# q, k and v as plain fp32 products in a one-core macaron block (expert layer, attention, expert layer)

## The chip, the core and the metric

The kernel runs on one core of a Trainium2 chip. The core has a matrix engine (TensorE; PE in the profile, and PEld for its loads of stationary operands), a vector engine (VectorE, DVE), a scalar engine (ScalarE, ACT), GpSimd (POOL) and a queue for transfers (SyncE, SP). They run side by side and wait for each other through semaphores. The metric is the device time of the kernel in microseconds (us), the median of its runs.

## The reference

All in fp32. x has 16 sequences of 256 rows of 128. An expert layer picks one of eight experts for each row; it is computed twice and stands before and after the attention. The attention, cut to what matters:

```python
x = x + 0.5 * ffn(layernorm(x))
x = x + attention(layernorm(x), Wq, Wk, Wv, Wo)      # 16 heads of 64
x = x + 0.5 * ffn(layernorm(x))

# attention
q = (x @ Wq).reshape(B, T, 16, 64).transpose(0, 2, 1, 3)   # x: 16 x 256 x 128, Wq: 128 x 1024
k = (x @ Wk).reshape(B, T, 16, 64).transpose(0, 2, 1, 3)
v = (x @ Wv).reshape(B, T, 16, 64).transpose(0, 2, 1, 3)
q, k = rope(q), rope(k)
attn = softmax(q @ k.T / 8)
out = (attn @ v) @ Wo
```

## The kernel before, in words

The first expert layer groups the rows by expert through DRAM and multiplies them in 48 tiles; the second does the same. Between them stands the attention, a loop over the 16 sequences ("batches" below). Batches 1 to 4 and 5 to 14 are two runs of a hardware loop, the first and the last batch are written out. The order of every engine's work is written by hand.

A batch has two halves of eight heads, a half has four slots of two heads: half 0 and half 1 below. In each slot TensorE (`pe_slot`) makes the scores of two heads, transposes the exponentials E of the slot before in two groups of four (`pe_turn_e`, through the one bank 4, which ScalarE must copy out between the groups), and multiplies the transposed E by V for the slot before that (`pe_pv`). Between these stands the preparation of the next half: six projections (products 0 to 5: q for the two row tiles, k for the two, v for the two), the turning of the rotated q and k (`pe_turn_qk`), and in half 0 the product with Wo (`pe_wo`). In half 0 the projections 0 to 3 of the next half stand in the first two slots (0 at the end of the first, 1 between the two groups of transposes of the second, 2 after the second group, 3 after V), 4 and 5 one after the other at the end of the fourth slot, and then the transposes of the next batch's x. In half 1 projections 0 to 3 stand alike, 4 and 5 in the third slot around the second group of transposes.

VectorE takes the maxima of the scores, rotates q and k out of banks 6 and 7 (two multiplications, L1055 and L1058, whose sum GpSimd makes, L1181), scales half of E, and adds. ScalarE makes the exponentials and copies transposed E, V and x's transpose out of the banks.

A projection (`pe_project`, L782 to L788) multiplies a 128x128 piece of x's transpose by 128x512 of a weight. Its operands are split in a high part, rounded to fp32r (the format that TensorE takes in a shorter product), and the low rest, and three products are summed in one bank: high by high, high by low, low by high. The split of x's transpose is made once a batch, by ScalarE (`act_x_hi`, L960) and then VectorE (`dve_x_lo`, L1045), and TensorE waits for the second before the next transposes into bank 4. The weights are split once, by GpSimd in the first expert layer (L726 to L731).

Of the kernel before, what the change touches and what calls it, by code (L numbers as in the profile page):

```python
# [26 lines left out]
P = 128  # L27
# [58 lines left out]
def macaron_kernel(nc, x, wq, wk, wv, wo, wr, br, w1, b1, w2, b2, consts, out):  # L86
# [9 lines left out]
    with ExitStack() as ctx:  # L96
# [22 lines left out]
        w_hi = sb("w_hi", [P, 6, 512], F32R)  # L119
        w_lo = sb("w_lo", [P, 6, 512], F32R)  # L120
# [27 lines left out]
        xT_hi = sb("xT_hi", [P, SEQ], F32R)  # L148
        xT_lo = sb("xT_lo", [P, SEQ], F32R)
        rot_u = sb("rot_u", [P, 2, 512])  # L150
        rot_w = sb("rot_w", [P, 2, 512])
        rot = w_raw[:, 0:2 * QT, :].rearrange("p (k t) c -> p k t c", k=2)
# [10 lines left out]
        ET_even = sb("ET", [P, 2, QT * SEQ])  # L163
        ET = (ET_even[:, :, :], w_raw[:, 2 * QT:2 * QT + 2, :])
# [21 lines left out]
        w_hi_set = sem("w_hi_set")  # L186
        w_lo_set = sem("w_lo_set")
# [55 lines left out]
        xT_hi_set = sem("xT_hi_set")  # L243
        xT_lo_set = sem("xT_lo_set")
# [472 lines left out]
        def ffn_gpsimd(pool, s, n):  # L717
# [7 lines left out]
            if n == 0:  # L725

                pool.wait_ge(attn_w_in, 16 * 7)
                pool.tensor_copy(w_hi[:, :, :], w_raw[:, :, :]).then_inc(w_hi_set, 1)
                pool.wait_ge(w_hi_set, 1)
                pool.tensor_tensor(w_lo[:, :, :], w_raw[:, :, :], w_hi[:, :, :].bitcast(F32),  # L730
                                   ALU.subtract).then_inc(w_lo_set, 1)  # L731
# [51 lines left out]
        def pe_project(pe, half, m, at):  # L783
            kind, t = m // QT, m % QT
            for a, (xs, ws) in enumerate(((xT_hi, w_hi), (xT_hi, w_lo), (xT_lo, w_hi))):
                mm = pe.matmul(bank[at][:, :], xs[:, t * P:(t + 1) * P], ws[:, 2 * kind + half, :],  # L786
                               start=(a == 0), stop=(a == 2))
            mm.then_inc(proj_mm, 1)  # L788
# [29 lines left out]
        def pe_pv(pe, b, g):  # L818
            half, j = g // PAIRS, g % PAIRS
            pe.wait_ge(et_set, HEADS * b + 2 * g + 2)  # L820
            if j == 0:
                pe.wait_ge(v_set, 4 * b + 2 * half + 2)
            wait(pe, ot_set, NP * b + g)
            for kt in range(QT):
                for x in range(2):
                    i = 2 * j + x
                    mm = pe.matmul(bank[PV_BANK][HEAD * x:HEAD * x + HEAD, 0:SEQ], V[:, half, kt, i * HEAD:(i + 1) * HEAD],  # L827
                                   ET[g % 2][:, x, kt * SEQ:(kt + 1) * SEQ], start=(kt == 0), stop=(kt == QT - 1))
            mm.then_inc(pv_mm, 1)
# [7 lines left out]
        def pe_slot(pe, b, half, s, first, last):  # L837
# [5 lines left out]
            if s == 0 and half == 1 and not last:  # L843
                pe.wait_ge(xT_lo_set, b + 2)
# [53 lines left out]
            if s == 0 and prep:  # L898
                pe.wait_ge(xT_lo_set, b + half + 1)
# [24 lines left out]
        def attention_tensor(pe):  # L924
            pe.wait_ge(w_lo_set, 1)
            pe_turn_x(pe, 0, first=True)
            pe.wait_ge(xT_lo_set, 1)
# [32 lines left out]
        def act_x_hi(act, b):  # L960
            act.wait_ge(xT_mm, b + 1)
            act.activation(xT_hi[:, :], bank[T_BANK][:, 0:SEQ], ACT.Copy).then_inc(xT_hi_set, 1)
# [7 lines left out]
        def act_et(act, b, g, x):  # L970
            act.wait_ge(et_mm, HEADS * b + 2 * g + x + 1)
            wait(act, pv_mm, NP * b + g - 1)
            act.activation(ET[g % 2][:, x, :], bank[T_BANK][:, :], ACT.Copy).then_inc(et_set, 1)  # L973
# [11 lines left out]
        def act_batch(act, b, first=False, last=False):  # L985
            for half in range(2):
                for s in range(PAIRS):
# [15 lines left out]
                    if s == 3 and half == 0:  # L1003
                        act_v(act, tau, 1, 0, 6)
                        act_v(act, tau, 1, 1, 7)
                        if not last:
                            act_x_hi(act, b + 1)
# [5 lines left out]
        def attention_scalar(act):  # L1013
            act_x_hi(act, 0)
# [29 lines left out]

        def dve_x_lo(dve, b):  # L1045
            dve.wait_ge(xT_hi_set, b + 1)
            dve.tensor_tensor(xT_lo[:, :], bank[T_BANK][:, 0:SEQ], xT_hi[:, :].bitcast(F32),
                              ALU.subtract).then_inc(xT_lo_set, 1)
# [55 lines left out]
        def dve_slot(dve, b, half, s, first, last, rest):  # L1104
# [25 lines left out]
            elif s == 3 and half == 0:  # L1130
                if not first:
                    dve_measure(dve, b - 1)
                if not last:
                    dve_x_lo(dve, b + 1)
# [17 lines left out]
        def attention_vector(dve):  # L1152
            dve_xn(dve, 0, first=True)
            dve_x_lo(dve, 0)
# [51 lines left out]
        def attention_gpsimd(pool):  # L1206
            pool.wait_ge(w_lo_set, 1)
# [114 lines left out]
```

## Time and profile before

| | us |
|---|---|
| median of three runs | 1105.23 |
| lowest, highest | 1103.8, 1111.07 |
| profiled execution, its own time | 1110.59 |
| its span | 1108.8 |
| TensorE busy (loads of stationary operands) | 969.4 (711.3) |
| VectorE, ScalarE, GpSimd busy | 851.2, 561.0, 554.2 |
| the three products of a projection, L786, 192 times each | 94.1, 77.1, 76.9 |

The span is the profiled part of the execution. Busy times overlap between engines, and within TensorE too: its matmuls are pipelined, so the start of one to the start of the next tells more than their lengths. The expert layers take up to about 172 us and from about 960 us on, the attention lies between. Batches 6 to 14 take the same time each.

### The profile page before, as it was taken

How to read it: one execution, taken by the hardware profiler on the slowest of the kernel's cores; microseconds unless marked ns; L12 is line 12 of the kernel's file. 1: busy time of each engine (PE TensorE's matmuls, PEld its weight loads, DVE VectorE, ACT ScalarE, POOL GpSimd, SP SyncE). 2: the span in 40 equal slices, each digit the busy share in tenths (PEclk: the TensorE clock that was granted, in tenths of full speed). 3: DMA queues.
4: the chain of work that ended last, by engine and by line, in shares of the span. 5: the costliest groups of instructions: out<-in, count | busy, mean ns of one | idle time of the engine just before them, and what ended most of it. 6: DMA issues, size and time to landing. Idle time of an engine off the chain costs nothing.

```text
span 1108.8 us, 23871 instructions
## 1 busy us (share of the span) xinstructions
PE 969.4 (87%) x6449; PEld 711.3 (64%) x6450; DVE 851.2 (77%) x2176; ACT 561.0 (51%) x1719; POOL 554.2 (50%) x526
## 2 busy tenths in 40 slices
PE   3479997789999998999999999999999996679984
PEld 3469985566666665665666666666666564669873
DVE  7557797888888987788877888878878873567775
ACT  1223333566666665666566566565656664223321
POOL 0571414875555654546555565555655551460372
PEclk9679998999999998999999999999999996679997
DMA  9832321000000000000000000000000000032224
GB/s 232 254 94 63 89 56 22 20 11 1 0 0 0 1 0 0 1 0 0 0 0 0 0 0 0 0 0 0 0 0 0 0 1 1 29 84 66 67 77 136
DMA packets 52966, 36.16 MB, mean 33 GB/s; under 512 B 8736, under 2 KB 47680, under 8 KB 52928
## 3 DMA queue, kind: packets, MB, share of 16 engines
q1 hardware_dynamic: 48576, 26.80, 9.5%
q0 software_dynamic: 4352, 8.94, 2.6%
q8 instruction: 13, 0.21, 0.1%
q14 instruction: 25, 0.20, 0.1%
HBM read 19.95 MB, written 15.77 MB: 32 GB/s over the span
## 4 chain that ended last, share of the span: by engine, by line
PE 60%; DVE 15%; ACT 9%; issue 9%; POOL 5%; DMA 2%; DVEq 1%; ACTq 0%; SPq 0%; POOLq 0%
PE bank L814 10%; PE bank L827 9%; PE bank L786 8%; PE bank L805 8%; PE bank L368 5%; PE bank L833 5%; PE bank L347 5%; ACT E L980 4%; PE bank L357 3%; PE bank L794 3%; ACT ET L973 2%; DVE negmax L1072 2%; DVE rot_u L1055 2%; DVE E L1082 2%; DVE rot_w L1058 2%
## 5 line engine op out<-in xcount | busy, mean ns | idle before, releaser
L1188 POOL TENSOR_SCALAR E<-E,recip 128x256 f32<-128x256 f32 x256 | 248.3, 979 | 242.1 <-DVE recip L1078 242.1
L980 ACT ACTIVATE E<-bank,negmax 128x256 f32<-128x256 f32 x512 | 234.7, 477 | 11.7 <-DVE negmax L1072 10.0
L1181 POOL TENSOR_TENSOR w_raw<-rot_u,rot_w 128x512 f32<-128x512 f32 x128 | 163.4, 1279 | 115.5 <-DVE rot_w L1058 113.0
L814 PE MATMUL bank<-con,E 128*128 128x128 f32 x1024 | 168.7, 288 | 36.0 <-ACT w_raw L973 15.1
L1072 DVE TENSOR_REDUCE negmax<-bank 128x2 f32<-128x512 f32 x256 | 164.0, 681 | 34.1 <-PE bank L805 32.0
L814 PEld LDWEIGHTS bank<-con,E 128*128 128x128 f32 x1024 | 109.8, 142 | 113.5 <-issue 36.7
L1082 DVE TENSOR_SCALAR E<-E,recip 128x256 f32<-128x256 f32 x256 | 150.0, 627 | 4.5
L805 PE MATMUL bank<-qk 64*128 64x256 f32 x1024 | 145.2, 402 | 0.3 <-DVE qk L1065 0.3
L639 DVE TENSOR_SCALAR shared<-bank,b_col 128x128 f32<-128x128 f32 x384 | 108.2, 344 | 38.1 <-PE bank L357 33.9
L973 ACT ACTIVATE w_raw<-bank 128x512 f32<-128x512 f32 x128 | 77.5, 605 | 113.5 <-PE bank L814 113.5
L973 ACT ACTIVATE ET<-bank 128x512 f32<-128x512 f32 x128 | 77.7, 607 | 107.8 <-PE bank L814 107.8
L465 ACT ACTIVATE shared<-bank 128x512 f32<-128x512 f32 x96 | 57.3, 597 | 132.8 <-PE bank L347 131.4
L805 PEld LDWEIGHTS bank<-qk 64*128 64x128 f32 x1024 | 88.2, 186 | 50.5 <-issue 37.7
L1065 DVE COPY qk<-bank 128x512 f32<-128x512 f32 x128 | 87.4, 687 | 33.6 <-PE bank L794 33.6
L368 PE MATMUL bank<-W,shared 128*128 x768 | 102.7, 277 | 6.7 <-DVE shared L639 6.3
L786 PE MATMUL bank<-w_hi,xT_hi 128*128 128x512 f32 x192 | 94.1, 490 | 16.6 <-DVE rot_w L1058 14.4
L980 ACT ACTIVATION_READ_ACCUMULATOR E<-bank,negmax 128x1 f32 x512 | 108.1, 211 | 0.0
L723 POOL DMA_INDIRECT grouped_x<-XN,place x64 | 64.4, 1007 | 83.3 <-DVE place L599 64.7
L368 PEld LDWEIGHTS bank<-W,shared 128*128 128x128 f32 x768 | 93.3, 192 | 9.3 <-issue 9.2
L1055 DVE TENSOR_TENSOR rot_u<-bank,con 128x512 f32<-128x512 f32 x128 | 87.1, 681 | 11.5 <-PE bank L786 11.3
L752 POOL DMA_INDIRECT XN<-grouped_y,place x48 | 46.4, 966 | 88.5 <-DMA grouped_y<-Y 75.6
L1058 DVE TENSOR_TENSOR rot_w<-bank,con 128x512 f32<-128x512 f32 x128 | 86.6, 677 | 0.0
(112 smaller groups left out, 1571.8 us busy)
## 6 DMA issues: line engine op xcount, KB each, us to landing
grouped_y<-Y SPq DMA_DIRECT2D x72, 64.0 KB, 1.6
XG<-grouped_x SPq DMA_DIRECT2D x48, 64.5 KB
XG<-grouped_x SPq DMA_DIRECT2D x48, 64.0 KB
X<-in_x SPq DMA_DIRECT2D x4, 512.0 KB, 6.9
out<-X SPq DMA_DIRECT2D x8, 256.0 KB, 4.3
grouped_x<-blank SPq DMA_DIRECT2D x1, 1548.0 KB, 20.3
grouped_x<-blank SPq DMA_DIRECT2D x1, 1536.0 KB, 8.9
E<-in_w SPq DMA_DIRECT2D x1, 1024.0 KB, 16.9
```

Of the source, the lines that this page charges most:

```text
L368: mm = pe.matmul(bank[5 + p][:, 0:D], HT[:, p, c, :], W2[:, bass.ds(e2 * (FC * D) + c * D, D)], start=(c == 0), stop=(c == FC - 1))
L786: mm = pe.matmul(bank[at][:, :], xs[:, t * P:(t + 1) * P], ws[:, 2 * kind + half, :], start=(a == 0), stop=(a == 2))
L805: mm = pe.matmul(bank[2 * p + x][:, t * SEQ:(t + 1) * SEQ], qk[rows, half, j, 0, t * P:(t + 1) * P], qk[rows, half, j, 1, :], start=True, ...
L814: mm = pe.transpose(bank[T_BANK][:, kt * SEQ + t * P:kt * SEQ + (t + 1) * P], E[:, g % 2, x, t, kt * P:(kt + 1) * P], ident)
L973: act.activation(ET[g % 2][:, x, :], bank[T_BANK][:, :], ACT.Copy).then_inc(et_set, 1)
L980: ins = act.activation(E[:, p, x, t, :], bank[2 * p + x][:, t * SEQ:(t + 1) * SEQ], ACT.Exp, bias=negmax[:, p, x, t:t + 1], accum_out=tota ...
L1055: dve.tensor_tensor(rot_u[:, pb, :].rearrange("p (h d) -> p h d", d=HEAD), src.rearrange("p (h d) -> p h d", d=HEAD), table(kind, 0, t).un ...
L1058: dve.tensor_tensor(rot_w[:, pb, :].rearrange("p (h j d) -> p h j d", j=2, h=HALF)[:, :, ::-1, :], src.rearrange("p (h j d) -> p h j d", j ...
L1072: dve.tensor_reduce(negmax[:, p, x, :], bank[2 * p + x][:, :].rearrange("p (t s) -> p t s", t=QT), AX.X, ALU.max, negate=True).then_inc(ma ...
L1082: ins = dve.tensor_scalar(E[:, p, 0, t, :], E[:, p, 0, t, :], recip[:, p, 0, t:t + 1], None, ALU.mult)
L1181: pool.tensor_tensor(rot[:, m // QT, m % QT, :], rot_u[:, m % 2, :], rot_w[:, m % 2, :], ALU.add).then_inc(rot_set, 1)
L1188: ins = pool.tensor_scalar(E[:, p, 1, t, :], E[:, p, 1, t, :], recip[:, p, 1, t:t + 1], None, ALU.mult)
```

## The change

The projection becomes one product of plain fp32 operands. The raw weights `w_raw` and the unsplit transpose `xT` are used, the four split tensors go, and with them GpSimd's two operations on the weights, VectorE's subtraction and its semaphore; TensorE waits for ScalarE's copy instead. `w_raw` now lives on through the attention, so the rotated q and k (`rot`) and every second transposed E (`ET`), which lay in it, have memory of their own. The slots and all other products are the same. The diff, without the lines that only rename:

```diff
@@ -116,8 +116,6 @@
         blank = sb("blank", [P, D + 1])
         ones = sb("ones", [P, PT * EXPERTS])
         w_raw = sb("w_raw", [P, 6, 512])
-        w_hi = sb("w_hi", [P, 6, 512], F32R)
-        w_lo = sb("w_lo", [P, 6, 512], F32R)
         Wo = sb("Wo", [P, HEADS // 2, D])
 
         stats = sb("stats", [P, TILES, 6])
@@ -145,11 +143,10 @@
             "p (k n e) -> p k n e", k=PARTS, e=EXPERTS - 1)
 
         xn = sb("xn", [P, QT, D])
-        xT_hi = sb("xT_hi", [P, SEQ], F32R)
-        xT_lo = sb("xT_lo", [P, SEQ], F32R)
+        xT = sb("xT", [P, SEQ])
         rot_u = sb("rot_u", [P, 2, 512])
         rot_w = sb("rot_w", [P, 2, 512])
-        rot = w_raw[:, 0:2 * QT, :].rearrange("p (k t) c -> p k t c", k=2)
+        rot = sb("rot", [P, 2, QT, 512])
         qk = sb("qk", [P, 2, PAIRS, 2, SEQ])
         W1_lo = sb("W1_lo", [P, EXPERTS * DFF], F32R)
         V = sb("V", [P, 2, QT, 512])
@@ -160,8 +157,7 @@
 
         W1_raw = (E[:, :, :, :, :].rearrange("p r x t s -> p (r x t s)"), V[:, :, :, :].rearrange("p h t s -> p (h t s)"))
         W1_HALF = EXPERTS * DFF // 2
-        ET_even = sb("ET", [P, 2, QT * SEQ])
-        ET = (ET_even[:, :, :], w_raw[:, 2 * QT:2 * QT + 2, :])
+        ET = sb("ET", [P, 2, 2, QT * SEQ])
         OT = shared[:, :].rearrange("p (j s) -> p j s", j=HEADS // 2)
 
         ident = con[:, C_ID:C_ID + P]
@@ -722,13 +715,6 @@
                 for t in range(part * PT, (part + 1) * PT):
                     pool.indirect_dma_start(out=grouped_x[part], out_offset=bass.IndirectOffsetOnAxis(ap=place[:, t:t + 1], axis=0),
                                             in_=XN[:, t, 0:WIDTH[part]], in_offset=None).then_inc(s.scattered[part], 16)
-            if n == 0:
-
-                pool.wait_ge(attn_w_in, 16 * 7)
-                pool.tensor_copy(w_hi[:, :, :], w_raw[:, :, :]).then_inc(w_hi_set, 1)
-                pool.wait_ge(w_hi_set, 1)
-                pool.tensor_tensor(w_lo[:, :, :], w_raw[:, :, :], w_hi[:, :, :].bitcast(F32),
-                                   ALU.subtract).then_inc(w_lo_set, 1)
             results_stored(pool, s, 0)
             for t in range(PT if n == 0 else AHEAD):
                 gather(pool, s, t)
@@ -782,10 +768,8 @@
 
         def pe_project(pe, half, m, at):
             kind, t = m // QT, m % QT
-            for a, (xs, ws) in enumerate(((xT_hi, w_hi), (xT_hi, w_lo), (xT_lo, w_hi))):
-                mm = pe.matmul(bank[at][:, :], xs[:, t * P:(t + 1) * P], ws[:, 2 * kind + half, :],
-                               start=(a == 0), stop=(a == 2))
-            mm.then_inc(proj_mm, 1)
+            pe.matmul(bank[at][:, :], xT[:, t * P:(t + 1) * P], w_raw[:, 2 * kind + half, :], start=True, stop=True
+                      ).then_inc(proj_mm, 1)
 
         def pe_turn_qk(pe, n, j, at):
             pe.wait_ge(rot_set, 4 * n + 4)
@@ -896,7 +880,7 @@
             if not (first and g < 2):
                 pe_pv(pe, *behind(b, g, 2))
             if s == 0 and prep:
-                pe.wait_ge(xT_lo_set, b + half + 1)
+                pe.wait_ge(xT_set, b + half + 1)
                 pe.wait_ge(qk_set, 4 * n + 3)
                 pe_project(pe, 1 - half, 0, 6)
             elif s == 1 and prep:
@@ -922,9 +906,9 @@
                     pe_slot(pe, b, half, s, first, last)
 
         def attention_tensor(pe):
-            pe.wait_ge(w_lo_set, 1)
+            pe.wait_ge(attn_w_in, 16 * 7)
             pe_turn_x(pe, 0, first=True)
-            pe.wait_ge(xT_lo_set, 1)
+            pe.wait_ge(xT_set, 1)
             pe_project(pe, 0, 0, 6)
             pe_project(pe, 0, 1, 7)
             for m in range(2, 6):
@@ -957,9 +941,9 @@
             act.wait_ge(proj_mm, 6 * n + 5 + t)
             act.activation(V[:, half, t, :], bank[at][:, :], ACT.Copy).then_inc(v_set, 1)
 
-        def act_x_hi(act, b):
+        def act_x(act, b):
             act.wait_ge(xT_mm, b + 1)
-            act.activation(xT_hi[:, :], bank[T_BANK][:, 0:SEQ], ACT.Copy).then_inc(xT_hi_set, 1)
+            act.activation(xT[:, :], bank[T_BANK][:, 0:SEQ], ACT.Copy).then_inc(xT_set, 1)
 
         def act_ot(act, b, g):
             act.wait_ge(pv_mm, NP * b + g + 1)
@@ -1041,11 +1025,6 @@
                                         mv[:, bass.ds(tile, 1), 0:1].squeeze(1), rstd[:, bass.ds(tile, 1)],
                                         ALU.subtract, ALU.mult)
             ins.then_inc(xn_set, 1)
-
-        def dve_x_lo(dve, b):
-            dve.wait_ge(xT_hi_set, b + 1)
-            dve.tensor_tensor(xT_lo[:, :], bank[T_BANK][:, 0:SEQ], xT_hi[:, :].bitcast(F32),
-                              ALU.subtract).then_inc(xT_lo_set, 1)
 
         def dve_rope(dve, n, m):
             kind, t, pb = m // QT, m % QT, m % 2
@@ -1151,7 +1128,6 @@
 
         def attention_vector(dve):
             dve_xn(dve, 0, first=True)
-            dve_x_lo(dve, 0)
             for m in range(4):
                 dve_rope(dve, 0, m)
             for j in range(2):
@@ -1204,7 +1180,6 @@
                         pool_rot(pool, tau, 2 * s - 1)
 
         def attention_gpsimd(pool):
-            pool.wait_ge(w_lo_set, 1)
             for m in range(4):
                 pool_rot(pool, 0, m)
             results_stored(pool, ffn[0], 1)
```

TensorE's instructions at the second slot of a half, before: scores (L805), transposes of E (L814) with projections 1 and 2 after them, V (L827), projection 3.

```order
L805 MATMUL bank<-qk 128x256 x4
L814 MATMUL bank<-con,E 128x128 x4
L786 MATMUL bank<-w_hi,xT_hi 128x512
L786 MATMUL bank<-w_lo,xT_hi 128x512
L786 MATMUL bank<-w_hi,xT_lo 128x512
L814 MATMUL bank<-con,E 128x128 x4
L786 MATMUL bank<-w_hi,xT_hi 128x512
L786 MATMUL bank<-w_lo,xT_hi 128x512
L786 MATMUL bank<-w_hi,xT_lo 128x512
L827 MATMUL bank<-w_raw,V 64x256 x4
```

The same place in the changed program, where the lines of the scores, transposes, V and projections are 789, 798, 811 and 771:

```order
L789 MATMUL bank<-qk 128x256 x4
L798 MATMUL bank<-con,E 128x128 x4
L771 MATMUL bank<-w_raw,xT 128x512
L798 MATMUL bank<-con,E 128x128 x4
L771 MATMUL bank<-w_raw,xT 128x512
L811 MATMUL bank<-ET,V 64x256 x4
```

Nothing changed places; three instructions became one.

## Rows read from the trace of the kernel before

**Rows 1.** Timeline of TensorE (start us, length us, ...), x's transposes of two batches.
```profile
584.67 0.38 PE L780 MATMUL bank<-con,xn 128*128 128x128 f32 x2
...
630.31 0.38 PE L780 MATMUL bank<-con,xn 128*128 128x128 f32 x2
```
**Rows 2.** Chain of waits in one batch (start us, length us, what), its projections.
```profile
565.40 0.89 PE bank L786 x3
...
569.36 0.70 PE bank L786 x3
...
571.08 0.89 PE bank L786 x3
...
583.24 1.61 PE bank L786 x6
...
589.71 0.90 PE bank L786 x3
```
**Rows 3.** Timeline of TensorE, a projection led by a wait, and what follows.
```profile
565.33 0.50 PE L786 MATMUL bank<-w_hi,xT_hi 128*128 128x512 f32 x1
565.66 0.40 PE L786 MATMUL bank<-w_lo,xT_hi 128*128 128x512 f32 x1
565.90 0.39 PE L786 MATMUL bank<-w_hi,xT_lo 128*128 128x512 f32 x1
566.22 1.14 PE L805 MATMUL bank<-qk 64*128 64x256 f32 x8
```
**Rows 4.** Instructions of three lines (ns min/median/max, first and last start, forms).
```profile
L794 PE MATMUL bank<-con,w_raw x512: 272/273/422, 182.8 to 907.4; 128*128 128x128 f32 x171
...
L827 PE MATMUL bank<-ET,V x512: 378/380/689, 198.3 to 938.2; 128*64 128x256 f32 x171
...
L786 PE MATMUL bank<-w_lo,xT_hi x192: 389/396/632, 174.7 to 903.5; 128*128 128x512 f32 x192
```
**Rows 5.** Timeline of TensorE, one group of scores, cut after two, four, eight records.
```profile
584.98 0.49 PE L805 MATMUL bank<-qk 64*128 64x256 f32 x2
...
584.98 0.70 PE L805 MATMUL bank<-qk 64*128 64x256 f32 x4
...
584.98 1.14 PE L805 MATMUL bank<-qk 64*128 64x256 f32 x8
```
**Rows 6.** Timeline of TensorE, the transposes of E behind those scores.
```profile
586.26 0.66 PE L814 MATMUL bank<-con,E 128*128 128x128 f32 x4
```
**Rows 7.** Timeline of TensorE and VectorE, half 1, third slot, up to product 5.
```profile
596.15 1.14 PE L805 MATMUL bank<-qk 64*128 64x256 f32 x8
...
597.21 0.66 PE L814 MATMUL bank<-con,E 128*128 128x128 f32 x4
...
597.54 1.27 DVE L1072 TENSOR_REDUCE negmax<-bank 128x2 f32<-128x512 f32 x2
...
600.06 0.50 PE L786 MATMUL bank<-w_hi,xT_hi 128*128 128x512 f32 x1 [0.85 <-DVE rot_w L1058]
```
**Rows 8.** Timeline of TensorE, transposes and Wo, in batch 3 and batch 8.
```profile
337.39 0.66 PE L814 MATMUL bank<-con,E 128*128 128x128 f32 x4
338.33 2.05 PE L833 MATMUL bank<-Wo,shared 128*128 128x128 f32 x16 [0.28 <-DVE rot_w L1058]
...
572.97 0.66 PE L814 MATMUL bank<-con,E 128*128 128x128 f32 x4
573.46 1.95 PE L833 MATMUL bank<-Wo,shared 128*128 128x128 f32 x16
```
**Rows 9.** Timeline of GpSimd, weights; then the page's group of the gathers.
```profile
81.56 6.77 POOL L730 TENSOR_TENSOR w_lo<-w_raw,w_hi 128x3072 fp32r<-128x3072 f32 x1
...
L752 POOL DMA_INDIRECT XN<-grouped_y,place x48 | 46.4, 966 | 88.5 <-DMA grouped_y<-Y 75.6
```
**Rows 10.** Stretches (us; PE, PEld, DVE, ACT, POOL busy, records; clock; DMA).
```profile
173.30:180.20 6.90, 5.94 (x13) 3.58 (x13) 4.42 (x8) 0.25 (x1) 2.58 (x3) 0.51 0.23 3
...
422.50:429.30 6.80, 5.34 (x19) 3.17 (x19) 4.09 (x10) 4.20 (x13) 1.98 (x2) 0.50 0.00 0
```

More of the change, by code:

```diff
@@ L185, in macaron_kernel @@
         w1_lo_set = sem("w1_lo_set")
-        w_hi_set = sem("w_hi_set")
-        w_lo_set = sem("w_lo_set")
         b1_turned = sem("b1_turned")
@@ L242, in macaron_kernel @@
         xT_mm = sem("xT_mm")
-        xT_hi_set = sem("xT_hi_set")
-        xT_lo_set = sem("xT_lo_set")
+        xT_set = sem("xT_set")
         proj_mm = sem("proj_mm")
@@ L827, in pe_pv @@
                     mm = pe.matmul(bank[PV_BANK][HEAD * x:HEAD * x + HEAD, 0:SEQ], V[:, half, kt, i * HEAD:(i + 1) * HEAD],
-                                   ET[g % 2][:, x, kt * SEQ:(kt + 1) * SEQ], start=(kt == 0), stop=(kt == QT - 1))
+                                   ET[:, g % 2, x, kt * SEQ:(kt + 1) * SEQ], start=(kt == 0), stop=(kt == QT - 1))
             mm.then_inc(pv_mm, 1)
@@ L843, in pe_slot @@
             if s == 0 and half == 1 and not last:
-                pe.wait_ge(xT_lo_set, b + 2)
+                pe.wait_ge(xT_set, b + 2)
             if started:
@@ L972, in act_et @@
             wait(act, pv_mm, NP * b + g - 1)
-            act.activation(ET[g % 2][:, x, :], bank[T_BANK][:, :], ACT.Copy).then_inc(et_set, 1)
+            act.activation(ET[:, g % 2, x, :], bank[T_BANK][:, :], ACT.Copy).then_inc(et_set, 1)
         def act_exp(act, b, g, x):
@@ L1006, in act_batch @@
                         if not last:
-                            act_x_hi(act, b + 1)
+                            act_x(act, b + 1)
                     if last and half == 1 and s == 1:
@@ L1013, in attention_scalar @@
         def attention_scalar(act):
-            act_x_hi(act, 0)
+            act_x(act, 0)
             for t in range(QT):
@@ L1132, in dve_slot @@
                     dve_measure(dve, b - 1)
-                if not last:
-                    dve_x_lo(dve, b + 1)
             if rest and half == 1 and s >= 2:
```

## The prediction

> **What bounds the kernel now.** I read the page first: TensorE is the busiest engine, and most of the span is the attention loop, so I went to that loop. The transposes of x (one pair for each batch) are the loop's tick: they start 45.64 us apart [rows 1], and the batches from the sixth on repeat to a few hundredths of a microsecond. Next the chain of waits inside one batch [rows 2]. What the reader is to see: the chain stays on TensorE through almost the whole batch and runs over the projections in six places, seven products in all: 565.40, 569.36, 571.08, the pair at 583.24, 589.71 [rows 2] and 600.06 [rows 7]. Between the last two it leaves TensorE for some 7 us, where the softmax of ScalarE, then VectorE's scaling, rotation, maximum and rotation again decide, and TensorE stands idle for 0.85 us [rows 7]. A batch has twelve projections; so five of them lie where something else decides. TensorE is the bound, with one place of slack in each batch.
>
> **The price of one product.** A projection today is three fp32r products of 512 columns. Led by a wait they take 0.33, 0.24 and 0.32 us, 0.89 us from the first to the next group's start [rows 3]; three that follow others without a wait take 0.70 (569.36 in [rows 2]). So a pass of 512 columns costs about 0.235 us, and 0.89 is three of these and 0.19 of waiting and loading at the two ends.
> The trace of before holds no fp32 product of 512 columns on the whole array, but two that bound it. Every fp32 product stands in the trace as two records. The durations of one record are 272 ns for 128 columns, 378 ns for 256 columns of fp32, and 389 ns for 512 columns of fp32r [rows 4]. From 128 to 256 columns fp32 adds 106 ns, 0.83 ns a column, which is two cycles at 2.4 GHz; the fp32r record has twice the columns of the second for the same time, one cycle a column. The scores say the same: two records on two halves of the array start together and last 0.49 us, four last 0.70, all eight 1.14, so each pair of 256 columns costs 0.215 us [rows 5]. A record of 512 columns is then 0.43 us and a product, two of them, 0.86 against 0.70: **+0.16 us**. The ends stay as they are, since both kinds load one 128x128 stationary operand first. The low bound is a rate of half that per record, if the two halves of the array in rows 5 share a stream: 0.43 for the product, -0.27. The high bound is a record at twice the fp32r step, 0.47, so 0.94 for the product, +0.24. I take +0.16, because rows 4 and 5 are fp32 and differ from the wanted shape only by the columns.
> The Trainium skill (FP8 and Floating Point Precision, section TensorE Precision Notes) says that true fp32 makes four passes through the array. That speaks against this change, which gives up three passes for it, and rows 4 agree: two records at two cycles a column. Four passes as long as today's would make the product 0.94 and the sum below about +30 us instead of +16.
>
> **Part by part, in a settled batch** (batches 5 to 14).
> - Seven products on the chain: 7 x 0.16 = +1.12.
> - Half 0, product 1 (between the two transposes of E that share bank 4, while ScalarE copies the first out): the chain passes it by. Between 0 and 0.16; the longer product would end within hundredths of the moment at which the copy frees the bank now, +0.03.
> - Half 1, products 1, 2, 3 and 4: TensorE has 0.85 us idle before 600.06 [rows 7], and they add 3 x 0.16 and, for product 1, again between two transposes of E, at most 0.16, I take 0.11: 0.59. But three of them (0.43) lie ahead of the scores that VectorE's maximum reads. These scores end at 597.21 plus some hundredths, and the maximum starts at 597.54 [rows 7]: 0.25 of slack. 0.43 - 0.25 = +0.18. If there were no cover at all it would be 0.59.
> - x's transpose: ScalarE's copy stays, VectorE's subtraction goes. Scores to transposes of E is 1.28 us here (584.98 [rows 5] to 586.26 [rows 6]) and 1.06 elsewhere (596.15 to 597.21 [rows 7]); the 0.22 goes, and the scores are what is late next: -0.21. ScalarE's copy comes later by the two longer products before it, and so do the scores, so it stays hidden.
> - Together 1.12 + 0.03 + 0.18 - 0.21 = **+1.12 us**. Ten batches: +11.2.
>
> **The other batches.** Batches 1 to 4 also carry half of the expert results' add-back on VectorE, and TensorE waits for VectorE before Wo: transposes to Wo take 0.94 us in batch 3 and 0.49 in batch 8 [rows 8]. This 0.45 swallows most of what products 0 to 3 of half 0 add (3 x 0.16 + 0.03 = 0.51). So 1.12 - 0.45 = 0.67 each. Batch 0 waits elsewhere in its first half and I give it the same: 5 x 0.67 = +3.4. The last batch prepares nothing in its second half and turns no x: 0.51 + 2 x 0.16 = +0.8. Six products stand ahead of batch 0, four of them at the half clock (173.3 to 180.2 [rows 10]), where +0.16 becomes +0.32; part of them is hidden by VectorE's rotations, and the subtraction of x goes here too: +0.6.
> **Sum: 11.2 + 3.4 + 0.8 + 0.6 = +16 us.**
>
> **Edits at nothing.** GpSimd's two operations on the weights (rounding and subtraction) go. The subtraction, the longer one, took 6.77 us, and GpSimd's next work is the gather, which waits for stored results for 75.6 us in all [rows 9]: what they free becomes waiting. With that cover gone they would cost their own time once, at most twice 6.77 us; below nothing is excluded since nobody waits for them. TensorE's wait for the weights becomes a wait for their load, done long before. The rotation's output and the odd ET get memory of their own: same instructions, same waits. The feed-forward stages are untouched.
>
> **To the time.** The profiled execution took 1110.6 us (span 1108.8), 5.4 more than the median of the three timed runs, 1105.2, which spread from 1103.8 to 1111.1. 1110.6 + 16 = 1126.6 for an execution like it; against the median, 1105.2 + 16 = **1121 us**.
>
> **Rivals.**
> - *No cover, chance 0.12.* The slack of half 1 and of batches 1 to 4 is an accident of VectorE's and GpSimd's timing, and VectorE's own work shifts with the scores it waits for. Then every product costs: 192 x 0.16 = +31, nothing back: 1136 us. For it: the chain is on TensorE nearly everywhere. Against it: the idle 0.85 us repeats in each batch.
> - *Half-rate stream, chance 0.06; the one on the faster side.* The paired records of rows 5 share one stream, and a 512-column record alone on the array takes 0.215. A product is then 0.43 against 0.70, -0.27; on the chain 7 x -0.27 - 0.21 = -2.1 a batch, over 15.5 batches -32: 1073 us. It decides from the point where a projection's second record starts less than 0.35 us after the first. For it: rows 5 alone can't refuse it. Against it: the step from 128 to 256 columns in rows 4.
> - *The clock gives it back, chance 0.12.* Three stretches of the attention run at 1.2 GHz: 6.9, 3.4 and 6.8 us, the first and last in [rows 10], all of them after TensorE had idled. Longer products leave less idle time. If all three went, half of their 17 us, 8.5, comes back: +7.5, 1113 us. Against it: the waits ahead of them (start, first batch, the statistics after batch 4) are VectorE's and stay. The opposite, another such stretch, is in the upper end.
> - That the change doesn't do what it says can be left aside: of TensorE's three instructions for a projection the changed program has one, as the order of its instructions shows.
>
> **How the numbers follow.** Forecast 0.70: 1121, by itself 1114 to 1130 (price of a product 0.12 to 0.20, and 3 us of scatter of the median). The range takes in the clock's return and the uncovered case, 1111 to 1137; it leaves out the half-rate case and tails. This kernel's measurement can tell about 1%, 11 us, from no change: 1116.3 is the border. Above it lie nine tenths of the forecast, the uncovered case and a small part of the clock's: 0.77. Same: 0.17, the clock's case and the low tail. Faster: 0.06, the half-rate case.
>
> **What would show it.** In the changed profile: two records for each projection, the second 0.43 us after the first; a group led by a wait 1.05 us long; the transposes of x 46.8 us apart in the settled batches; the wait ahead of the last projection of half 1 down from 0.85 to about 0.4; scores to transposes 1.06 after x's transposes; no VectorE subtraction; the same stretches at half clock. Wrong would be: records closer than 0.35 us, a period under 46.1 or over 47.5, or E's scaling on VectorE growing with the new overlap.

## The result, and the profile of the changed kernel

The changed kernel takes **1120.45 us** (median of four runs, 1119.98 to 1122.71), the kernel before 1106.58 beside it (1103.8 to 1111.07): a ratio of 1.0125, interval 1.0087 to 1.0164 (this ratio and those below are formed over all executions and differ a little from the quotient of the medians). By the bound of 2% that is the same time; it is slower, by 9.6 to 18.1 us. The forecast was 1121, with the range 1111 to 1137. That closeness is in part luck. The two profiled executions differ by 9.9 us (1110.59 and 1120.45), not by 16, and the 1105.2 to which the 16 was added was low: beside the three groups of experiments the kernel before gave medians of 1110.44 (7 runs), 1110.62 (19 runs) and 1106.29 (17 runs). Two errors partly cancel, and the experiments were made to part them. The executions of the kernel before lie between 1103.6 and 1112.8 us, those of the changed one between 1119.98 and 1122.71. The profiled one of before is among its longer ones, and there is no trace of a short one. So what follows accounts for the difference of these two traces; what makes up the further 4 us to the difference of the medians, 13.9, stays open.

The page after, its head: the span, the busy time of each engine, and the granted clock in 40 slices.

```profile
span 1118.5 us, 23454 instructions
...
PE 990.2 (89%) x6257; PEld 674.0 (60%) x6258; DVE 841.5 (75%) x2160; ACT 560.4 (50%) x1719; POOL 542.1 (48%) x524
...
PEclk9999999999999998999999999999999997669997
```

TensorE's busy time rose by 20.8 us (969.4 before) while the span rose by 9.7 (1108.8 before): a good part of the longer products lies beside other work. VectorE lost 16 instructions, the subtractions of x, and 9.7 us in all; its scaling of E has a part in that, with 144.6 us where it had 150.0.

The records of the one line of the projections (ns min/median/max, first and last start), then TensorE's timeline at the first two slots of half 0 in batch 8 (start us, length us), which answers to [rows 3] and to the first rows of [rows 2].

```profile
L771 PE MATMUL bank<-w_raw,xT x384: 592/593/1223, 173.2 to 913.8; 128*128 128x512 f32 x192
```

```profile
568.27 1.13 PE L771 MATMUL bank<-w_raw,xT 128*128 128x512 f32 x2
569.33 1.14 PE L789 MATMUL bank<-qk 64*128 64x256 f32 x8
...
572.31 1.02 PE L771 MATMUL bank<-w_raw,xT 128*128 128x512 f32 x2
573.27 1.08 PE L811 MATMUL bank<-ET,V 128*64 128x256 f32 x8
```

192 projections, two records each. The one led by a wait holds TensorE from 568.27 to 569.33, 1.06 us, where [rows 3] have 0.89; the one that only follows the transposes holds it from 572.31 to 573.27. A record lasts 0.59 us where the fp32r record of [rows 4] lasts 0.39: 0.20 more, close to the 0.21 that 512 columns take at one cycle each. The next view is x's transpose with the work behind it in batches 8 and 9, against [rows 1, 5, 6], and then the third slot of half 1 with its last projection, against [rows 7].

```profile
586.50 1.98 PE L771 MATMUL bank<-w_raw,xT 128*128 128x512 f32 x4
588.32 0.38 PE L766 MATMUL bank<-con,xn 128*128 128x128 f32 x2
588.63 1.14 PE L789 MATMUL bank<-qk 64*128 64x256 f32 x8
589.69 0.66 PE L798 MATMUL bank<-con,E 128*128 128x128 f32 x4
...
634.87 0.38 PE L766 MATMUL bank<-con,xn 128*128 128x128 f32 x2
```

```profile
600.06 1.14 PE L789 MATMUL bank<-qk 64*128 64x256 f32 x8
601.12 0.66 PE L798 MATMUL bank<-con,E 128*128 128x128 f32 x4
601.62 1.02 PE L771 MATMUL bank<-w_raw,xT 128*128 128x512 f32 x2
...
603.78 1.13 PE L771 MATMUL bank<-w_raw,xT 128*128 128x512 f32 x2 [0.66 <-DVE rot_w L1037]
604.84 1.08 PE L811 MATMUL bank<-ET,V 128*64 128x256 f32 x8
```

The tick is now 634.87 - 588.32 = 46.55 us where [rows 1] have 45.64. Scores to transposes behind x's transposes take 1.06 (588.63 to 589.69), the 1.28 of [rows 5, 6] is gone. TensorE still waits 0.66 us for VectorE's rotation 3 ahead of product 5, against 0.85 in [rows 7]. The chain of waits shows who sets that place:

```profile
597.29 1.03 ACT E L964 x4
...
599.46 0.56 DVE E L1061
...
600.62 0.60 DVE rot_w L1037
...
601.85 0.68 DVE negmax L1051
...
603.13 0.61 DVE rot_w L1037
```

From 597.3 to 603.7 the chain is on ScalarE and VectorE alone, as it was before: a softmax, a scaling, rotation 2, a maximum over 1.3 us, rotation 3. TensorE's product 5 stands behind all of it.

**Where the 9.7 us came from**, from the start of the first scores of each batch in both traces (batch 15 up to the last product with Wo):

| part | predicted | measured |
|---|---|---|
| up to the first scores | +0.6 | -0.48 |
| batch 0 | +0.67 | -1.45 |
| batches 1 to 4 | 4 x 0.67 = +2.7 | +0.57, +0.54, +0.57, +0.55 = +2.2 |
| batches 5 to 14 | 10 x 1.12 = +11.2 | +0.79 and 9 x 0.926 = +9.1 |
| batch 15 | +0.8 | +0.80 |
| after it | 0 | -0.56 |
| sum | +16 | +9.7 |

The +0.80 of batch 15 can be read only because both traces run at half clock for 27.3 us there (924.3 to 951.6 before, 934.5 to 961.8 after). That is a fourth stretch in the attention, where the prediction counts three. It is also where much of the whole time's wander sits: the changed kernel takes 74.58 us for this batch, and the experiment with its rotation moved, which has the same code there, takes 71.86 with 20.5 us at half clock.

### The profile page after: what moved, and what is told of

It reads as the page before. It is cut to its first block, busy times and chain, and to the rows that moved or that the text cites. A ratio compares the mean times of both kernels' runs of the same rounds, so it can differ in the third digit from the quotient of the medians.

```text
span 1118.5 us, 23454 instructions
## 1 busy us (share of the span) xinstructions
PE 990.2 (89%) x6257; PEld 674.0 (60%) x6258; DVE 841.5 (75%) x2160; ACT 560.4 (50%) x1719; POOL 542.1 (48%) x524
## 4 chain that ended last, share of the span: by engine, by line
PE 66%; DVE 12%; issue 7%; ACT 7%; POOL 5%; DMA 2%; DVEq 0%; SPq 0%; ACTq 0%; POOLq 0%
PE bank L771 11%; PE bank L798 11%; PE bank L789 10%; PE bank L811 10%; PE bank L361 5%; PE bank L817 5%; PE bank L340 5%; ACT ET L957 3%; ACT E L964 3%; PE bank L350 3%; PE bank L778 3%; DVE E L1061 2%; DVE rot_u L1034 2%; DVE rot_w L1037 2%; POOL grouped_x L716 2%
## 5 line engine op out<-in xcount | busy, mean ns | idle before, releaser
L957 ACT ACTIVATE ET<-bank 128x512 f32<-128x512 f32 x256 | 155.3, 606 | 227.6 <-PE bank L798 227.6
L1157 POOL TENSOR_TENSOR rot<-rot_u,rot_w 128x512 f32<-128x512 f32 x128 | 162.2, 1269 | 124.7 <-DVE rot_w L1037 122.2
L771 PE MATMUL bank<-w_raw,xT 128*128 128x512 f32 x384 | 206.0, 626 | 12.9 <-DVE rot_w L1037 11.2
L1061 DVE TENSOR_SCALAR E<-E,recip 128x256 f32<-128x256 f32 x256 | 144.6, 606 | 4.6
L811 PE MATMUL bank<-ET,V 128*64 128x256 f32 x1024 | 143.3, 402 | 0.0
L811 PEld LDWEIGHTS bank<-ET,V 128*64 128x64 f32 x1024 | 63.7, 139 | 67.2 <-issue 46.9
L771 PEld LDWEIGHTS bank<-w_raw,xT 128*128 128x128 f32 x384 | 59.6, 192 | 60.0 <-issue 28.4
```

Source lines behind the costliest of these rows:

```text
L771: pe.matmul(bank[at][:, :], xT[:, t * P:(t + 1) * P], w_raw[:, 2 * kind + half, :], start=True, stop=True).then_inc(proj_mm, 1)
L957: act.activation(ET[:, g % 2, x, :], bank[T_BANK][:, :], ACT.Copy).then_inc(et_set, 1)
L1061: ins = dve.tensor_scalar(E[:, p, 0, t, :], E[:, p, 0, t, :], recip[:, p, 0, t:t + 1], None, ALU.mult)
L1157: pool.tensor_tensor(rot[:, m // QT, m % QT, :], rot_u[:, m % 2, :], rot_w[:, m % 2, :], ALU.add).then_inc(rot_set, 1)
```

## The experiments

In each comparison the number that tells most is the period: the mean from batch to batch over batches 6 to 14, 45.63 before and 46.55 after. It repeats to 0.02 us, where the whole time of one kernel wanders by several. The experiments ran in three groups, each beside its own runs of the kernel before; a kernel with one run has no interval, and its whole time says little.

### The two terms apart: the product, and x's hand-off

The changed kernel with VectorE's subtraction and TensorE's wait for it put back:

```diff
+            dve.wait_ge(xT_set, b + 1)
+            dve.tensor_tensor(xT_lo[:, :], bank[T_BANK][:, 0:SEQ], xT[:, :], ALU.subtract).then_inc(xT_lo_set, 1)
...
-                pe.wait_ge(xT_set, b + half + 1)
+                pe.wait_ge(xT_lo_set, b + half + 1)
```

> The changed kernel, but VectorE still subtracts (bank 4 minus the copy of x's transpose) and TensorE still waits for that. Theory (the chain: the product costs +0.16 where it lies on the chain, the hand-off of x gives 0.21 back): the settled period is the changed kernel's 46.55 us plus 0.21, 46.76, so +1.13 over the 45.63 of before, and 14 to 18 us over before in all. Rival (the hand-off is hidden, the product costs less than thought): 46.55, no difference from the changed kernel.

Measured: 1125.07 us beside 1110.44 for before, ratio 1.0145 (1.0103 to 1.0188). TensorE's timeline, x's transposes of two batches and what follows the first:

```profile
590.38 0.38 PE L768 MATMUL bank<-con,xn 128*128 128x128 f32 x2
590.69 1.14 PE L791 MATMUL bank<-qk 64*128 64x256 f32 x8
591.97 0.65 PE L800 MATMUL bank<-con,E 128*128 128x128 f32 x4
...
637.15 0.38 PE L768 MATMUL bank<-con,xn 128*128 128x128 f32 x2
```

The period is 46.76, and the 1.28 from scores to transposes is back (590.69 to 591.97). The subtraction is worth 0.21 a batch on top of the new products. The mirror image is the kernel before without the subtraction; its third pass takes the high part again, so it leaves out the low part of x's transpose:

```diff
-            for a, (xs, ws) in enumerate(((xT_hi, w_hi), (xT_hi, w_lo), (xT_lo, w_hi))):
+            for a, (xs, ws) in enumerate(((xT_hi, w_hi), (xT_hi, w_lo), (xT_hi, w_hi))):
```

> The kernel before with its three fp32r passes, but no subtraction on VectorE: the third pass takes the high part of x's transpose again, so the low part is left out. Theory: settled period 45.63 - 0.21 = 45.42 us, and the first scores 0.44 us earlier (VectorE's 0.42 and its wait); about 3.5 us less in all. Rival (hand-off hidden): 45.63.

Measured: 1103.48 us (one run), period 45.42. The first scores came 1.29 us earlier (182.97 against 184.26), not the 0.44 expected: 0.29 of it stands ahead of x's transposes, and behind them the half clock held for 3.4 us instead of 6.8. The hand-off gives 0.21 with either kind of product, so the two terms add, and the products alone cost 46.55 - 45.42 = +1.13 a batch.

### What a product costs: columns or instructions

The changed kernel with each projection in two instructions of 256 columns:

```diff
-            pe.matmul(bank[at][:, :], xT[:, t * P:(t + 1) * P], w_raw[:, 2 * kind + half, :], start=True, stop=True
-                      ).then_inc(proj_mm, 1)
+            for h in range(2):
+                cols = slice(h * 256, h * 256 + 256)
+                mm = pe.matmul(bank[at][:, cols], xT[:, t * P:(t + 1) * P], w_raw[:, 2 * kind + half, cols],
+                               start=True, stop=True)
+            mm.then_inc(proj_mm, 1)
```

> The changed kernel with each projection as two products of 256 columns instead of one of 512, the same stationary operand loaded again. Theory (fp32 is paid by the column, two cycles each, and the loads hide behind the stream): four records 0.215 us apart, product length and settled period as in the changed kernel, 46.55 to 46.65 us. Rival (a fixed price for each record or load): +0.1 us or more for each product, 47.2 us or more.

Measured: 1117.76 us (one run), period 46.60. TensorE's timeline, a projection led by a wait and the scores behind it:

```profile
569.48 1.13 PE L773 MATMUL bank<-w_raw,xT 128*128 128x256 f32 x4
570.54 1.14 PE L792 MATMUL bank<-qk 64*128 64x256 f32 x8
```

Four records take the 1.06 us of the two above, and a batch of twelve products 0.05 us more. The price goes by the column, and a further instruction on the same stationary operand is nearly free.

### GpSimd's split of the weights

The changed kernel with GpSimd's rounding and subtraction put back ahead of its gathers:

```diff
+                pool.tensor_copy(w_hi[:, :, :], w_raw[:, :, :]).then_inc(w_hi_set, 1)
+                pool.wait_ge(w_hi_set, 1)
+                pool.tensor_tensor(w_hi[:, :, :], w_raw[:, :, :], w_hi[:, :, :].bitcast(F32),
+                                   ALU.subtract).then_inc(w_hi_set, 1)
             results_stored(pool, s, 0)
```

> The changed kernel with GpSimd's two operations on the weights put back in their old place in the first expert layer; nobody reads what they write. Theory (what they take was waiting): same time as the changed kernel, the first scores within 0.1 us of its 183.8. Rival (they hold back the gathers or VectorE): up to 9.5 us more, or first scores 0.4 us later, since x's first transposes stand 0.44 us earlier in the changed kernel.

Measured: 1121.62 us (one run), 1.2 over the changed kernel's profiled execution; GpSimd worked on the weights for 9.5 us, so its work is hidden. Against the expectation the first scores came at 184.36, not within 0.1 of 183.78. Nothing ties that to the split: over the runs here first scores lie from 182.68 to 184.91, and two without the split have them later (first experiment 184.77, two halves 184.81). The 1.2 us lie in batch 0, 1.33 longer for a reason given below. An effect of half a microsecond on the first expert layer can't be told from this wander by one run.

### Fewer passes: how far the slots without cover reach

The kernel before with one of its three passes left out, without the subtraction:

```diff
-            for a, (xs, ws) in enumerate(((xT_hi, w_hi), (xT_hi, w_lo), (xT_lo, w_hi))):
+            for a, (xs, ws) in enumerate(((xT_hi, w_hi), (xT_hi, w_lo))):
```

> As the run with the hand-off alone, but each projection is two fp32r passes; the third, and with it part of the result's precision, is left out. A product is 0.235 us shorter. Theory (VectorE's chain from the first rotation to the second Wo product takes over in half 0, as it has in half 1, so only five products of a batch still pay): settled period 45.42 - 5 x 0.235 = 44.2 us. Rival (each of seven products on the chain pays): 43.8 us.

Measured: 1085.34 us (one run), period 44.27. Against the 45.42 without the subtraction that is -1.15, five products of 0.23, not seven. Where projections shrink, more of them fall behind VectorE: the waits of TensorE grow ahead of Wo and ahead of product 5. Shorter products gain less than longer ones cost. Then only one pass:

```diff
-            for a, (xs, ws) in enumerate(((xT_hi, w_hi), (xT_hi, w_lo), (xT_lo, w_hi))):
+            for a, (xs, ws) in enumerate(((xT_hi, w_hi),)):
```

> One fp32r pass for each projection, both low parts left out; a product is 0.47 us shorter than before. Theory (five products pay): 45.42 - 5 x 0.47 = 43.1 us. Rival (seven pay): 42.1 us. A product of fp32 at this length would have been the half-rate case, so the run also bounds what that case could have been worth: about 40 us, less what VectorE's chain keeps.

Measured: 1088.91 us (one run), **more** than with two passes. The traces show where: batches 6 to 14 together take 400.4 us, with two passes 398.4. In the batches that ran at the full clock the period is 43.25, near the 43.1 of the theory; batches 7, 8, 11, 12 and 14 took 44.8 to 46.0. TensorE's timeline in batch 8, and the same stretch as a window (us; busy us and records of PE, PEld, DVE, ACT, POOL; granted clock; DMA share, GB/s):

```profile
589.02 0.80 PE L786 MATMUL bank<-w_hi,xT_hi 128*128 128x512 f32 x1 [1.45 <-DVE rot_w L1058]
...
591.65 2.08 PE L805 MATMUL bank<-qk 64*128 64x256 f32 x8
```

```profile
588.60:595.50 6.90, 6.48 (x26) 3.85 (x26) 3.39 (x6) 3.08 (x9) 3.11 (x3) 0.51 0.00 0
```

After 1.45 us of waiting for VectorE's rotation TensorE's clock is at 1.2 GHz: scores last 2.08 us instead of 1.14. The same wait stands in the batches that kept the full clock (1.45 to 1.46 in batches 6, 9, 10 and 13), so the wait alone doesn't bring the fall.

### The wait in half 1: VectorE's order

If rotation 3 came ahead of the maximum in this slot, product 5 would not wait. This was first prepared at full precision: in the kernel before, ScalarE copies x's transpose as it is, and GpSimd splits it, off the bank:

```diff
-                            act_x_hi(act, b + 1)
+                            act_x_raw(act, b + 1)
...
-                    dve_x_lo(dve, b + 1)
...
+                    if half == 1 and s == 0 and not last:
+                        pool_x(pool, b + 1)
```

> The kernel before, full precision, but ScalarE copies x's transpose raw out of bank 4 and GpSimd makes high and low parts from that copy, off the path; TensorE waits for the raw copy alone before it writes bank 4 again. Theory: the gain of the hand-off alone, settled period 45.42, about 3 us less than before in all, with the fp32r product kept. Rival (GpSimd's parts come late for product 0, or slow VectorE's scaling beside it): 45.6 or more, no gain.

Measured: 1106.18 us beside 1110.62, ratio 0.9974 (0.9954 to 0.9993), period 45.42: the -0.21 of the hand-off, with both low parts kept. On top of it the new order:

```diff
+            early = s == 2 and half == 1 and prep
+            if early:
+                dve_rope(dve, tau, 3)
             dve_max(dve, b, g)
```

> The run before this one, and in the third slot of half 1 VectorE rotates product 3 before it takes the maxima, so that product 5 need not wait. Theory: the 1.05 us that TensorE loses there shrinks; the maxima come 1.2 us later, their exponentials too, and the transposes of the next slot wait a little: 0.3 to 0.9 us less a batch, 44.5 to 45.1, 5 to 14 us less than before in all. Rival (the chain goes through the maxima and exponentials anyway): the wait moves to the next slot's transposes and the period stays at 45.4 or grows.

Measured: 1104.44 us, ratio 0.995 (0.9928 to 0.9973), period 44.97, -0.45. Part of the wait only moves: the maximum is later, and the transposes of the next slot wait for the scaling instead. Batch 1 fell too, to 44.97 from 45.54, but batches 2 to 4, where VectorE also adds expert results, rose to 46.3 from 46.0, and batch 0 to 50.1 from 47.3. So the later experiments limit the new order to batches 5 to 14. The same edit in the changed kernel:

```diff
+            early = s == 2 and half == 1 and prep and not first and not rest
```

> The changed kernel, and in the third slot of half 1 of batches 5 to 14 VectorE rotates product 3 before the maxima. In the kernel with three passes the same edit took 0.45 us off a settled batch. Theory (in half 1 VectorE and ScalarE set the end from the first rotation on, and the fp32 products 1 to 4 lie beside that): the slots from half 1's second to its last take about what they took there, 15.4 to 15.7 us instead of 16.16, so the period is 45.8 to 46.1. Rival (TensorE is the bound there too once the wait is gone): the four longer products show, and the period falls by 0.2 or less, 46.35 or more.

Measured: 1111.88 us (one run), period 45.83, -0.72. TensorE's timeline in the third slot of half 1:

```profile
598.96 1.14 PE L789 MATMUL bank<-qk 64*128 64x256 f32 x8
...
601.86 1.02 PE L771 MATMUL bank<-w_raw,xT 128*128 128x512 f32 x2
...
603.83 1.14 PE L789 MATMUL bank<-qk 64*128 64x256 f32 x8
```

The slot takes 4.87 us instead of 5.79, and product 5 starts without a wait. The last three slots of half 1 now take 15.43 us, and with the three fp32r passes and the same order they take 5.60 + 4.71 + 5.12 = 15.43 as well: there the kind of product costs nothing any more, VectorE and ScalarE set the time. In the old order these slots took 16.16 with fp32 and 15.88 with three passes. With two passes:

> Two fp32r passes for each projection (the product of x's low part is left out) with the same rotation edit in batches 5 to 14. Theory: the edit takes the 0.45 us off again, period 44.27 - 0.45 = 43.8 us, and in all 4 to 5 us under the two passes alone, some 1081 us. Rival (with shorter products VectorE's scaling decides everywhere): 44.2 us.

Measured: 1086.59 us, ratio 0.9809 (0.9772 to 0.9846), period 44.06, -0.21 where -0.45 was expected: a miss. The reason is the same floor: in the old order the last three slots already took 15.64 with two passes, and now they take 15.44, so 0.2 was all there was to gain. TensorE waits for the scaling in the next slot instead, whose transposes start 2.05 us behind the scores. With one pass:

> One fp32r pass for each projection (both low parts left out) with the rotation edit. With one pass alone the settled batches took 43.25 us or, where TensorE's clock fell to 1.2 GHz after the wait for product 5, 44.8 to 46.0. Theory (that wait is what the clock falls after): the wait goes, the clock stays at 2.4 GHz through batches 6 to 14, and they all take 42.8 to 43.2 us. Rival (the other waits, before Wo in half 0, are enough): the clock falls as before and some batches still take 44.8 or more.

Measured: 1082.0 us (one run), 6.9 less than one pass in the old order. TensorE's timeline in batch 8, and a window over nine batches:

```profile
585.89 0.49 PE L786 MATMUL bank<-w_hi,xT_hi 128*128 128x512 f32 x1 [0.24 <-DVE rot_w L1058]
...
587.33 1.13 PE L805 MATMUL bank<-qk 64*128 64x256 f32 x8
589.62 0.65 PE L814 MATMUL bank<-con,E 128*128 128x128 f32 x4 [1.15 <-DVE E L1082]
```

```profile
463.10:852.60 389.50, 345.51 (x2432) 231.03 (x2430) 326.78 (x630) 254.38 (x838) 230.47 (x216) 1.00 0.00 0
```

The period in the undisturbed batches is the same as before the edit (43.28 against 43.25), just above the 43.2 expected. The gain is the clock: the wait of 1.45 us is 0.24, and the clock holds at 2.4 GHz through every settled batch, which together take 389.5 us instead of 400.4. Last, the full-precision version with the new order where it pays:

> Full precision with three fp32r passes, x's parts made by GpSimd off the bank, and the rotation edit in batches 5 to 14 alone. With the edit in all batches, batches 6 to 14 took 44.97 us but batches 1 to 4 rose to 46.3 from 46.0, and batch 0 by some 2 us. Theory: 44.97 in batches 6 to 14 and 46.0 and 47.3 in the others, so about 7 us less than before, 1103 against 1110. Rival (the gain of single batches is lost to half-clock stretches elsewhere): no difference from the two runs with GpSimd's parts, 1104 to 1106.

Measured: **1101.37 us** (12 runs) beside 1106.29 (17 runs), ratio 0.993 (0.9907 to 0.9952), period 44.97; batch 0 took 48.47 and not the 47.3 expected. It is faster than the kernel before and, by the two ratios, about 2% faster than the changed one, with the precision of the three passes.

## Why the prediction was right or wrong

**Price of a product: right.** Seven products on the chain of batch 8 cost 1.13 us more, against 1.12. The bounds of -0.27 and +0.24 closed on 0.857 for a product without a wait, 0.43 a record, as rows of 128 and 256 columns had said. The Trainium skill (FP8 and Floating Point Precision, section TensorE Precision Notes) has true fp32 as four passes. The trace agrees with the count, 0.857 being four of 0.214; with four as long as the old 0.235 us a product would be 0.94.

**x's hand-off: right**, -0.208 against -0.21, and shown by two experiments from both sides. **Batch 15** too: +0.80, and +0.76 between the two experiments of the hand-off, which have their half-clock stretches alike.

**Half 1's cover: mis-sized.** The term of +0.18 measured +0.12, and the remaining wait 0.66, not 0.4. The step is that the maximum follows the scores once its slack is used up. Up to these scores the three products added 0.31 us and not 0.43, as product 1, between the two groups of transposes, cost 0.01 and not 0.11. The maximum started 1.39 us behind the start of the scores before (596.15 and 597.54 in [rows 7]) and 1.18 behind it after (600.06 above), so the slack was 0.21 and not 0.25. VectorE's timeline after:

```profile
601.24 1.29 DVE L1051 TENSOR_REDUCE negmax<-bank 128x2 f32<-128x512 f32 x2
```

0.31 - 0.21 leaves 0.10, and the maximum itself took 0.02 longer. The mechanism held; two sizes in it were off.

**Half 0: a missed gain.** Product 1 cost 0.00, not 0.03, since it fills the time until the copy frees the bank. The step that failed is the sentence's scope: it looked at product 1 alone. Behind it TensorE stood for VectorE a second time, at the second Wo. VectorE's timeline and TensorE's before, then TensorE's after:

```profile
575.00 0.67 DVE L1058 TENSOR_TENSOR rot_w<-bank,con 128x512 f32<-128x512 f32 x1
```

```profile
575.25 0.60 PE L814 MATMUL bank<-con,E 128*128 128x128 f32 x4
575.73 2.05 PE L833 MATMUL bank<-Wo,shared 128*128 128x128 f32 x16
577.72 0.44 PE L827 MATMUL bank<-ET,V 128*64 128x256 f32 x2
```

```profile
578.68 0.60 PE L798 MATMUL bank<-con,E 128*128 128x128 f32 x4
579.12 1.99 PE L817 MATMUL bank<-Wo,shared 128*128 128x128 f32 x16
581.04 1.08 PE L811 MATMUL bank<-ET,V 128*64 128x256 f32 x8
```

Rotation 3 ended at 575.67 and Wo began at 575.73. From the transposes to V it was 2.47 us, after it is 2.36: 0.11 of waiting was filled by the later arrival. That this wait is on rotation 3 is read from the two times and was not tried alone. With it a settled batch is 1.13 + 0.00 - 0.11 + 0.12 - 0.21 = +0.93, the +0.926 measured; the forecast had 1.12. Ten batches make 2.1 of the 6.3 us by which the sum was too high.

**Batches 1 to 4: right in kind, 0.11 too high each** (0.56 against 0.67, 0.4 in all). The wait before the first Wo went as forecast: transposes to Wo took 0.94 us in batch 3 [rows 8] and take 0.50 now. Behind it VectorE sets the second Wo, too, 0.06 us behind rotation 3 in both traces; batch 3 before and then after, VectorE's and TensorE's rows:

```profile
339.99 0.67 DVE L1058 TENSOR_TENSOR rot_w<-bank,con 128x512 f32<-128x512 f32 x1
340.72 2.05 PE L833 MATMUL bank<-Wo,shared 128*128 128x128 f32 x16
```

```profile
337.06 0.66 PE L798 MATMUL bank<-con,E 128*128 128x128 f32 x4
337.56 2.00 PE L817 MATMUL bank<-Wo,shared 128*128 128x128 f32 x16
...
339.17 0.67 DVE L1037 TENSOR_TENSOR rot_w<-bank,con 128x512 f32<-128x512 f32 x1
339.90 2.05 PE L817 MATMUL bank<-Wo,shared 128*128 128x128 f32 x16
```

So half 0's products 0 to 3 add 0.49 and all of it is swallowed, where the prediction had 0.45 of 0.51. The rest is half 1's cover, mis-sized as in the settled batches.

**Batch 0 and the start: wrong in sign.** +0.67 and +0.6 became -1.45 and -0.48, 3.2 us of the 6.3. Another 0.56 came back behind the last batch, in the second expert layer, where nothing was changed; its cause is open. Of the start's -0.48, 0.44 lies ahead of x's first transposes (172.72 before, 172.28 after), in the first expert layer. That is within its wander: the changed kernel with its rotation moved, the same code there, has them at 173.20. From these transposes to the first scores it took 11.54 us before and 11.49 after, with less half clock in it. In the rest two steps failed. The first is "the same stretches at half clock". Windows of the kernel after (two) and before (one), columns as above:

```profile
173.30:176.70 3.40, 3.40 (x5) 1.12 (x6) 1.29 (x2) 0.00 (x0) 0.18 (x1) 0.51 0.35 3
197.20:200.60 3.40, 3.35 (x14) 1.92 (x16) 3.16 (x6) 2.73 (x10) 3.07 (x3) 0.51 0.13 39
```

```profile
204.10:207.50 3.40, 3.34 (x16) 2.36 (x16) 2.24 (x5) 2.88 (x10) 2.51 (x3) 0.50 0.10 24
```

At the start the half clock holds for 3.4 us where [rows 10] have 6.9; in the changed kernel with its rotation moved it isn't there at all, and transposes to scores take 10.22. In batch 0 the stretch moved from 204.1 to 197.2, and there it sits ahead of a wait for VectorE's scaling:

```profile
198.27 1.98 PE L811 MATMUL bank<-ET,V 128*64 128x256 f32 x8
...
202.87 0.66 PE L798 MATMUL bank<-con,E 128*128 128x128 f32 x4 [1.35 <-DVE E L1061]
```

The third slot took 6.78 us instead of 5.61, but the fourth 8.28 instead of 10.56. That isn't the edit's doing. The kernel with the split off the bank and its last version run the same code in batch 0 and take 47.31 us with the stretch at 197.9 and 48.47 with it at 203.6. By that place all kernels here with fp32 products or three passes and the old order in batch 0 fall into two groups: 47.3 to 47.6 us with the stretch between 197 and 202 (after, the first experiment, two halves, the split off the bank), 48.35 to 49.6 with it between 201 and 208 (before, before without the subtraction, the weights' split, the new order of the changed kernel and the last version). Both groups have kernels of both kinds. So time came back by the clock, about 1.2 us here and some at the start, as in the rival, but not because the longer products left less idle time. What places the stretches stays open.

The second is that batch 0 was given what batches 1 to 4 got. With the stretch in its old place the fp32 products make it 48.65 and 48.35 us, against 48.77 before: -0.1 to -0.4. Its second half has no half clock in it and is the same in every kernel of a kind: 23.15 us before, 22.94 to 22.95 with three passes and without the subtraction on VectorE (three kernels), 22.65 to 22.67 with fp32 and without it (four kernels). So the hand-off gives 0.21 there, and the longer products give back 0.29 where the prediction had them cost. It hangs on VectorE, as these rows of the seventh slot show, VectorE's timeline before and after:

```profile
219.92 2.53 DVE L1082 TENSOR_SCALAR E<-E,recip 128x256 f32<-128x256 f32 x2
```

```profile
218.43 2.10 DVE L1061 TENSOR_SCALAR E<-E,recip 128x256 f32<-128x256 f32 x2
```

A scaling that took 2.53 us takes 2.10, and the slot 6.24 instead of 6.84, with longer products in it. Both scalings run beside GpSimd's sums of the rotations (219.01 to 221.53 before, 217.37 to 219.89 after), the second 0.15 us further into them; a scaling of the same size beside none took 0.84 (at 214.51 before). That points to what the two engines do to each other, but it was not tried alone. The prediction only watched for the opposite, a scaling that grows.

**The baseline: low.** The median of three runs stood 5.4 us under the profiled execution. The median of more runs lay 1 to 5 us higher. A difference of 9.9 on 1110.6 and a sum of 16 on 1105.2 end 0.8 us apart; only the first has its terms in two traces. The product without any cover (1136) and the half-rate stream (1073) are refused by the rows above: product 1 of half 0 costs nothing, and products 4 and 5 together take 1.82 us (586.50 to 588.32), where the half-rate case has the old 1.50 less 0.54.

## What to carry to other kernels

Price a matmul by columns times its rate and count only those on the chain, but walk the whole batch for each place where TensorE stands even for 0.1 us: each gives a little of a longer product back, and takes a little of a shorter one's gain. Compare periods of a repeating part between traces before medians of the whole; here they repeat to 0.02 us, while the medians of one unchanged kernel wandered by 5. And when products grow, look at what the vector engine does behind them: its order, not the products, set half 1, and moving one rotation was worth 0.72, 0.45 and 0.21 us a batch with fp32, three and two passes: each time what had lain above the same 15.43 to 15.44 us.

## What the runs showed of the hardware beyond that

Less work on TensorE can be slower: one pass took 1088.9 us, two took 1085.3 (one run each; 400.4 and 398.4 us for batches 6 to 14 in their traces), as the clock fell to 1.2 GHz at the wait of 1.45 us in five of these nine batches. It held through the same wait in the others, and in all nine with this wait at 0.24 us and one of 1.15 us a slot later; the length of one wait alone doesn't decide it, and what does is open. Two instructions of 256 fp32 columns cost what one of 512 costs, within 0.05 us a batch of twelve products. And the same code of the first batch took 47.3 or 48.5 us, by where 3.4 us of half clock fell.
